# Second attention: the value products of a key tile issued as one burst of 512 columns instead of two of 256

## The diff under test

All four value products of a step run over 512 columns in one burst, in the place of the first half; the second half is gone. The order becomes score pair 0, top 0, score pair 1, top 1, value products, top 2, top 3. Waits and buffers stay as they were; `start` clears `p_out` in each of the four products of step 0 over its full width.

```diff
-                def weigh(base, c, kt, part):
+                def weigh(base, c, kt):
                     u = (base * CYCLE + c) * KT + kt
-                    if part == 0:
-                        pe.wait_ge(s_exp, 2 * u + 2)
-                    if kt == 0 and part == 0:
+                    pe.wait_ge(s_exp, 2 * u + 2)
+                    if kt == 0:
                         if c % 2 == 0:
                             pe.wait_ge(s_v, base * QUADS + c // 2 + 1)
                         wait_pos(pe, s_o, base * CYCLE + c)
                     for h in range(4):
-                        last = nc.tensor.matmul(p_out[32 * h:32 * h + 32, part * HQ:(part + 1) * HQ], Vs[:, quad(c) % 2, kt, h, :],
-                                                prob[:, kt % 2, h, part * HQ:(part + 1) * HQ], start=(kt == 0 and part == 0),
-                                                stop=(kt == KT - 1), skip_group_check=True)
-                    if part:
-                        last.then_inc(s_pv, 1)
+                        last = nc.tensor.matmul(p_out[32 * h:32 * h + 32, :], Vs[:, quad(c) % 2, kt, h, :], prob[:, kt % 2, h, :],
+                                                start=(kt == 0), stop=(kt == KT - 1), skip_group_check=True)
+                    last.then_inc(s_pv, 1)
...
                             if i < 2:
                                 scores(base, c, kt, i)
-                            elif kt or c:
-                                weigh(base, c if kt else c - 1, (kt - 1) % KT, i - 2)
+                            elif i == 2 and (kt or c):
+                                weigh(base, c if kt else c - 1, (kt - 1) % KT)
                             if ahead:
                                 tops(base, c + 2, 4 * kt + i)
```

More of the change, by code:

```diff
@@ L38 @@
 KT = S // P
-HQ = GN // 2
 HALVES = B * QUADS * 2
@@ L1190, in _ @@
                 run(pe, step)
-                weigh(B - 1, CYCLE - 1, KT - 1, 0)
-                weigh(B - 1, CYCLE - 1, KT - 1, 1)
+                weigh(B - 1, CYCLE - 1, KT - 1)
                 turn_out(B - 1, CYCLE - 1, HALVES)
```

## The program it belongs to

```python
    scores = jnp.einsum('bhqd,bhkd->bhqk', q, k)
    attn = jax.nn.softmax(scores.astype(jnp.float32), axis=-1).astype(query.dtype)
    ctx = jnp.einsum('bhqk,bhkd->bhqd', attn, v)
```

## The kernel as it stood

| | |
|---|---|
| time, median of 3 | 1793.15 us (1791.01 to 1793.57) |
| profiled execution, span | 1785.5 us |
| PE busy, whole span | 1589.7 us (89%) |
| DVE busy, whole span | 1314.7 us (74%) |
| 600 to 1200 us: DVE reductions L1233 | 720, 479.5 us busy, 81.7 us idle before them, on PE |
| 600 to 1200 us: ACT exponentials L1217 | 360, 349.2 us busy, 201.7 us idle before them, on PE |
| granted TensorE clock, 700 to 800 us, 1100 to 1200 us | 1.00 |

### Its profile

How to read it: one execution, slowest core, us unless ns; L and a number is a source line. 1 busy time by engine, 2 the same in 40 slices (tenths; PEclk the granted TensorE clock), 3 DMA queues, 4 the chain that set the end, 5 groups by cost and what they waited for, 6 DMA issues and landing times. The chain is left out here.

```text
span 1785.5 us, 28641 instructions
## 1 busy us (share of the span) xinstructions
PE 1589.7 (89%) x9450; PEld 799.7 (45%) x9450; DVE 1314.7 (74%) x2449; ACT 1071.8 (60%) x1494; POOL 207.0 (12%) x206
## 2 busy tenths in 40 slices
PE   3556999966999999999999999999865999999998
PEld 3332666641233333333333333333333777777776
DVE  5977666577888887888878888888175666666665
ACT  3423444360566665666656666666745888888886
POOL 4111455560000000000000000000051000000000
PEclk7897999986899999999999999999978999999999
DMA  2000000035000000000000000000020000000000
GB/s 79 1 3 34 1 0 0 0 123 203 19 20 20 20 8 15 20 20 20 20 3 20 20 20 20 20 1 2 10 88 1 1 7 7 6 1 5 6 6 12
DMA packets 26376, 39.33 MB, mean 22 GB/s; under 512 B 4000, under 2 KB 10288, under 8 KB 26128
## 3 DMA queue, kind: packets, MB, share of 16 engines
q1 hardware_dynamic: 26256, 37.74, 6.5%
HBM read 22.26 MB, written 14.68 MB: 21 GB/s over the span
## 5 line engine op out<-in xcount | busy, mean ns | idle before, releaser
L1233 DVE TENSOR_REDUCE halfmax<-p_m 128x1 f32<-128x512 f32 x992 | 659.9, 689 | 121.4 <-PE p_m L1121 121.3
L1217 ACT ACTIVATE prob<-p_s 128x1024 f32<-128x1024 f32 x512 | 496.7, 1022 | 292.5 <-PE p_s L1129 289.3
L1121 PE MATMUL p_m<-K,Q 128*128 128x512 bf16 x992 | 387.5, 392 | 37.6 <-DVE halfmax L1233 19.4
L1144 PE MATMUL p_out<-prob,Vs 128*32 128x256 f32 x4096 | 324.0, 391 | 0.4 <-ACT prob L1217 0.4
L1129 PE MATMUL p_s<-Q,K 128*128 128x512 bf16 x1024 | 307.1, 383 | 8.7 <-issue 6.1
L1469 DVE TENSOR_TENSOR hid_parts<-hid,hid_parts 128x512 fp32r<-128x512 f32 x256 | 176.7, 690 | 135.7 <-ACT hid_parts L1408 134.4
L1121 PEld LDWEIGHTS p_m<-K,Q 128*128 128x128 bf16 x992 | 95.8, 97 | 323.9 <-DVE halfmax L1233 195.9
L1407 ACT ACTIVATE hid<-p_h,b 128x512 f32<-128x512 f32 x256 | 180.2, 704 | 18.7 <-PE p_h L689 18.7
L1408 ACT ACTIVATE hid_parts<-p_h,b 128x512 fp32r<-128x512 f32 x256 | 181.1, 707 | 0.0
L1144 PEld LDWEIGHTS p_out<-prob,Vs 128*32 128x32 f32 x4096 | 82.5, 108 | 152.9 <-issue 147.6
L1129 PEld LDWEIGHTS p_s<-Q,K 128*128 128x128 bf16 x1024 | 95.9, 98 | 104.1 <-issue 10.5
(11 more groups left out here) (228 smaller groups left out, 1899.5 us busy)
## 6 DMA issues: line engine op xcount, KB each, us to landing
Q<-q_parts SPq DMA_DIRECT2D x64, 96.0 KB
K<-k_parts SPq DMA_DIRECT2D x64, 96.0 KB
q_parts<-part SPq DMA_DIRECT2D x4, 768.0 KB, 4.3
k_parts<-part SPq DMA_DIRECT2D x4, 768.0 KB, 6.2
q_parts<-part SPq DMA_DIRECT2D x4, 512.0 KB, 5.0
k_parts<-part SPq DMA_DIRECT2D x4, 512.0 KB, 6.6
Q<-mrows SPq DMA_DIRECT2D x128, 3.0 KB
w<-in_L_ffn_W SPq DMA_DIRECT2D x1, 2048.0 KB, 8.0
```

Source lines behind the costliest of these rows:

```text
L1121: nc.tensor.matmul(top_bank(base, c, n), Q[:, q, pair, at:at + P], K[:, q, pair, par, kh * GN:(kh + 1) * GN], start=True, stop=True).then_ ...
L1144: last = nc.tensor.matmul(p_out[32 * h:32 * h + 32, part * HQ:(part + 1) * HQ], Vs[:, quad(c) % 2, kt, h, :], prob[:, kt % 2, h, part * HQ ...
L1217: nc.scalar.activation(prob[:, kt % 2, 2 * pair:2 * pair + 2, :], p_s[pair][:, :].rearrange("p (h n) -> p h n", h=2), ACT.Exp).then_inc(s_ ...
L1233: nc.vector.tensor_reduce(halfmax[:, c % 2, n:n + 1], top_bank(base, c, n), AX_X, ALU.max).then_inc(s_max, 1)
```

## A guess before measuring

It took TensorE to set the pace before and a 3.13 us loop over the tops' two buffers after; about -0.6 us per cycle times 30 cycles, -18 us, gave 1775 us, between 1757 and 1797.

## Timing with the edit

Run time went down by 1.1%.

The changed kernel takes 1772.01 us (median of 4, 1771.38 to 1778.54), the kernel before 1793.36 us beside it (1791.01 to 1795.48): ratio 0.9893, 95% interval 0.9862 to 0.9923. That is 21.3 us less, with an interval of 13.8 to 24.7 us.

What follows compares the result with a forecast made beforehand.

Steps and rivals of the forecast that it cites:

- a loop from top 2 over its reduction and top 0 to the next top 2: Plain step, two buffers: top 0 needs the previous top 2's reduction; 3.13 us, making a plain step about 0.05 us slower.
- TensorE's own work: Plain step: one burst costs 1.00 us instead of twice 0.57, so TensorE's work falls from 3.07 to about 2.80 us.
- irregular work: Steps with transposes, normalise or maxima split: TensorE's 0.3 us wait absorbs what was paid in full.
- the transposes of the maxima and of the output: Steps 1 and 3: transposes cost 0.42 us each, about 0.3 of each hides, so these steps fall by 0.25 us.
- the normalising: The step with normalise: its extra 0.19 us hides entirely in the wait, a change of -0.14 us.
- the split of the maxima: Step 0, where top 2 waited 0.62 us behind this split: falls by 0.1 to 0.2 us.
- Four plain intervals: The four plain steps of a cycle: slower because of the loop, they give back 0.2 us.
- The last cycles: The last two cycles, whose halves were already adjacent: hardly any change.
- way to a slower kernel: Loop longer than summed: 0.1 us over 240 steps is 24 us, about 1799 us; chance of slower 0.19.

## Looking back

### Why the prediction was right

Two words are used below: a burst is the four value products of a step (before, two half bursts of 256 columns), and a top is one of the four score products of a step whose row maxima VectorE reduces, on two buffers in turn.

**Main cause.** One burst instead of two takes a passage between the wide products and the 32-row value products off TensorE, in each of 240 steps. Before, it went 0.57 us from the first half to top 2, 0.32 us from there to the second half (starts at 884.56, 885.13 and 885.45 us), and 0.57 us to top 3: 1.46 us. With one burst it is 1.00 us to top 2 and 0.22 us from there to top 3, together 1.22 us. So 0.24 us a step, 58 us over 240 steps, leave TensorE's stream. The kernel before, from the first half burst (884.56) to the transposes of the maxima (886.34):

```profile
884.56 0.64 PE L1144 MATMUL p_out<-prob,Vs 128*32 128x256 f32 x8
...
885.13 0.39 PE L1121 MATMUL p_m<-K,Q 128*128 128x512 bf16 x1
...
885.45 0.64 PE L1144 MATMUL p_out<-prob,Vs 128*32 128x256 f32 x8
...
886.02 0.39 PE L1121 MATMUL p_m<-K,Q 128*128 128x512 bf16 x1
...
886.34 0.39 PE L1155 MATMUL p_t<-identb,mparts 128*12 128x128 bf16 x4
```

With the two halves kept as they were but issued side by side, the attention's stretch took 812.5 us, against 829.0 before and 810.7 with the single burst: the passage alone gives 16.5 of the 18.3 us, and halving the number of value products next to nothing. As a whole that kernel took 1780.6 us against 1794.9 (ratio 0.9924, interval 0.9899 to 0.9949), which overlaps the 0.9862 to 0.9923 of the changed kernel in part; so over the whole time a small part for the number of products is not excluded.

The Trainium skill, "TensorEngine Tiling (Array Packing)", section "Key Properties", says that changing the tiling mode drains the TensorE. The trace fits this and puts a size to it: a 512-column product takes 0.21 us, and the half burst behind it starts 0.32 us after it, so the way in costs 0.1 us; the other 0.14 us are the second 0.57 against the 0.43 that 256 more columns cost in the same burst (1.00 less 0.57).

In these rows the price goes with the narrow output and not with the change from bfloat16 to float32: the bfloat16 transposes into 12 rows also start 0.32 us after the top ahead of them (886.02 and 886.34), but the float32 transposes of the output, 128 rows wide, only 0.23 us after theirs, in the kernel before:

```profile
892.60 0.39 PE L1121 MATMUL p_m<-K,Q 128*128 128x512 bf16 x1
892.83 0.60 PE L1164 MATMUL p_t<-ident,xn 128*128 128x128 f32 x4
```

What the engine does in that time no row shows.

**Why only a third of it shows.** The prediction said that the two buffers of the maxima would then set the step, through a loop from top 2 over its reduction and top 0 to the next top 2, of 3.13 us. The trace after has 3.14 us: top 2, 0.43 us to its reduction, 0.69 for it, 0.06 to top 0, 0.65 to top 1, 0.31 to the burst, 1.00 to the next top 2. Before it was 3.07 to 3.08 us: a plain step got slower. Reading half of the columns in each reduction (0.42 instead of 0.69 us; the maxima then leave out half the keys), with TensorE's work unchanged, shows which of the two sets the step. The plain step of the kernel before stayed at 3.07 us; that of the changed kernel fell from 3.14 to 2.87 us, and the distance between the two kernels in the attention grew from 18.3 to 54.0 us. With the scores also ahead of the tops the step was 2.83 us, TensorE's stream alone. So TensorE saves 0.24 us and then waits about 0.3 us. One size was off: the prediction put TensorE's own work at 2.80 us, but 3.07 less the 0.14 us between twice 0.57 and 1.00, less 0.10 for the way in, is the 2.83 us that was measured. The slip had little effect, because the loop and not this sum sets the step.

**Where the 18 us come from.** The prediction said that the irregular work hides in that wait. Burst to burst, the intervals with the transposes of the maxima and of the output fell from 3.50 and 3.51 to 3.26 us each, that with the normalising from 3.27 to 3.14, that with the split of the maxima from 3.77 to 3.54: 0.85 us a cycle. Four plain intervals of 3.14 instead of 3.08 give back 0.25. The prediction had 0.25, 0.25, 0.14, 0.1 to 0.2, and 0.2 given back, together 0.6; measured 0.60 us a cycle, 18.0 us over the 30 cycles with tops, and 18.3 us in the attention. The last cycles, which it said would hardly change, indeed did not change: from the burst behind the transposes of the output to the last burst it took 25.42 us before (1261.96 to 1287.38) and 25.39 after (1252.64 to 1278.03). It also had the split of the maxima a little too small (0.23 us measured) and the loss in plain steps too (0.25); the two cancel. The times as a whole fell by 21.3 us, interval 13.8 to 24.7; what lies beyond the 18 us is inside that uncertainty and has not been traced.

**What was incomplete.** The prediction named one path, over top 0. There is a second one, over top 1, which it did not look at: tops 2 and 3 are issued side by side, their reductions run one behind the other (1.29 us for both), and top 1 waits for the second; with 0.43, 0.05, 0.32 and 1.00 us around it that path is 3.09 us. Moving both score pairs ahead of top 0 took the first path out of the way, was expected to give a step of 2.80 us and 1731 us, and gave 3.09 us and 1772.5 us. With half reductions in that same order the step fell to 2.83 us. In the changed kernel itself top 1's weights are loaded only 0.06 us before top 1 starts (880.48 and 880.54). The sum came out right without the second path only because the first is about 0.05 us longer, and that was luck.

**The side that did not come.** The prediction's way to a slower kernel was a loop 0.1 us longer, through a burst of more than 1.00 us or a later release of the buffer, which it put at 1799 us (just outside its own range, which ended at 1797). The burst measured 1.00 us, and the next weight load came 0.05 us after the reduction.

### What to carry to other kernels

Work taken off the engine that sets the pace counts only up to the next loop, and with two buffers that loop is quickly found: add up product, reduction, release and everything that stands between two uses of one buffer, once for each buffer, and count reductions of neighbouring products one behind the other. Two products side by side on a ring of two buffers make the second buffer wait for both reductions; two bursts of a narrow kind side by side save a passage between kinds of product. And look at irregular work as well: where the pacing engine now waits, work that used to lengthen every cycle in full (transposes, small vector chains) can hide in the wait, and here that was the whole gain: the plain steps themselves got slower.

### What the runs showed that was not expected

- Two halves of 256 columns side by side (16 records) and one burst of 512 (8) take the same 1.00 us to the next product; twice as many instructions and weight loads cost nothing that shows there.
- Reductions of 512 columns from PSUM (where TensorE writes) take 0.69 us alone, but two in a row 1.29 us: the second costs 0.60. At 256 columns it is 0.42 alone and 0.76 for two.
- With both score pairs ahead of the tops and short reductions, TensorE has no gap left, and a plain step is 2.83 us. The remaining 0.26 us of the 3.09 with whole reductions belong to VectorE's pair of reductions.
